# One graph-attention layer: the fetch of the transposed probabilities issued one step later, with three places in HBM

**Profiler page.** The page is one execution under the profiler, slowest core; times in us unless marked ns, Lnnn a source line. Parts: engine busy times, 40 slices in busy tenths (PEclk is TensorE's granted clock), DMA queues, the critical chain, the costliest instruction groups (busy, mean ns, idle before and its releaser), DMA issues.

```text
span 1155.7 us, 37772 instructions
## 1 busy us (share of the span) xinstructions
PE 1109.8 (96%) x12288; PEld 1024.0 (89%) x12288; DVE 1047.6 (91%) x4228; ACT 887.5 (77%) x3845; POOL 828.7 (72%) x1161
## 2 busy tenths in 40 slices
PE   5799999999999999999999999999999999999985
PEld 4699998999998898999999999988989999999974
DVE  3898998999998999999999999998999999999893
ACT  3787777888887787888887877877877888888871
POOL 4576776777776776877777867867777777778661
PEclk9999999999999999999999999999999999999996
DMA  5367777778777767778777777777777777677775
GB/s 180 103 215 240 245 217 228 259 225 259 235 237 223 246 220 243 252 224 262 226 254 233 228 246 231 230 249 218 240 239 237 234 242 253 221 244 235 232 211 169
DMA packets 149539, 265.28 MB, mean 230 GB/s; under 512 B 16480, under 2 KB 132960, under 8 KB 149344
## 3 DMA queue, kind: packets, MB, share of 16 engines
q1 hardware_dynamic: 130912, 162.19, 43.9%
q10 hardware_dynamic: 18432, 100.67, 28.0%
HBM read 136.97 MB, written 125.83 MB: 227 GB/s over the span
## 4 chain that ended last, share of the span: by engine, by line
PE 56%; DVE 14%; ACT 9%; DMA 9%; issue 5%; SPq 5%; ACTq 1%; POOL 1%; POOLq 0%; DVEq 0%
PE ps_turn L347 42%; DMA aside<-turned 9%; ACT probs L495 7%; DVE scores L595 7%; PE ps_scores L395 6%; PE ps_turn L410 5%; SPq L201 3%; DVE turned L612 3%; PE ps_turn L360 3%; ACT qk_t L472 2%; DVE o_lo L634 2%; DVE out_rows L644 1%; SPq L182 1%; DMA x_in<-in_x 1%; ACTq L507 1%
## 5 line engine op out<-in xcount | busy, mean ns | idle before, releaser
L495 ACT ACTIVATE probs<-scores,minus_max 128x128 f32<-128x128 f32 x1536 | 597.7, 394 | 127.8 <-DVE minus_max L595 127.8
L276 POOL TENSOR_TENSOR probs<-probs,factor 128x512 f32<-128x512 f32 x384 | 389.3, 1042 | 290.4 <-DVE factor L627 285.1
L595 DVE CUSTOM_DVE_ANT_0 scores<-ps_scores,adj_in 128x128 f32<-128x128 f32 x1536 | 333.5, 286 | 4.6 <-PE ps_scores L395 4.5
L495 ACT ACTIVATION_READ_ACCUMULATOR probs<-scores,minus_max 128x1 f32 x1536 | 295.5, 192 | 0.0
L612 DVE STREAM_TRANSPOSE turned<-probs 128x1536 f32<-128x1536 f32 x128 | 226.5, 1769 | 2.7 <-POOL probs L276 2.7
L604 DVE TENSOR_REDUCE max_abs<-scores 128x12 f32<-128x1536 f32 x128 | 221.7, 1732 | 0.0
L472 ACT ACTIVATE qk_t<-ps_turn 128x256 f32<-128x256 f32 x384 | 142.2, 370 | 41.4 <-DMA aside<-turned 23.8
L347 PE MATMUL ps_turn<-h_hi,w_q_hi 128*128 128x256 f32 x576 | 168.7, 293 | 4.8 <-DVE h_lo L582 4.3
L347 PE MATMUL ps_turn<-h_hi,w_k_hi 128*128 128x256 f32 x576 | 167.5, 291 | 5.2 <-DVE h_lo L582 4.9
L347 PE MATMUL ps_turn<-h_hi,w_q_lo 128*128 128x256 f32 x576 | 162.5, 282 | 0.0
L347 PE MATMUL ps_turn<-h_lo,w_q_hi 128*128 128x256 f32 x576 | 162.5, 282 | 0.0
(11 more groups left out here) (50 smaller groups left out, 2359.4 us busy)
## 6 DMA issues: line engine op xcount, KB each, us to landing
aside<-turned SPq DMA_DIRECT2D x512, 192.0 KB, 3.9
attn_t<-aside ACTq DMA_DIRECT2D x128, 768.0 KB, 4.8
x_in<-in_x SPq DMA_DIRECT2D x128, 192.0 KB, 4.5
out_rows_dram<-out_rows SPq DMA_DIRECT2D x128, 192.0 KB, 3.9
adj_in<-in_adj SPq DMA_DIRECT2D x128, 64.0 KB, 3.6
w_q<-in_L_gnn_Wq SPq DMA_DIRECT2D x1, 576.0 KB, 6.5
w_k<-in_L_gnn_Wk SPq DMA_DIRECT2D x1, 576.0 KB, 7.6
w_v<-in_L_gnn_Wv SPq DMA_DIRECT2D x1, 576.0 KB, 8.6
```

The source lines that it names most:

```text
L276: nc.gpsimd.tensor_tensor(probs[:, b, of, :], probs[:, b, of, :], factor[:, b, of].unsqueeze(2).to_broadcast([128, quads, nodes]), ALU.mul ...
L495: last = nc.scalar.activation(probs[:, b, h, :], scores[:, b, h // quads, h % quads, :], ACT.Exp, scale=-1.0, bias=minus_max[:, b, h // qu ...
L595: last = nc.vector.tensor_tensor_reduce(out=scores[:, graph % 2, t, j, :], in0=ps_scores[j][:, t * nodes:(t + 1) * nodes], in1=adj_in[:, p ...
```

**Starting point.**

| before | |
|---|---|
| median of 3 runs | 1154.52 us (1151.03 to 1157.67) |
| the profiled execution | 1157.52 us, its span 1155.7 us |
| TensorE (PE) busy | 1109.8 us, 96% |
| DVE busy | 1047.6 us, 91% |
| ACT busy | 887.5 us, 77% |
| POOL busy | 828.7 us, 72% |
| matmuls | 12,288 |
| four transfers `turned` to `aside`, each 192 KB | median 3.9 us from issue to landing |
| one transfer `aside` to `attn_t`, 768 KB | median 4.8 us from issue to landing |
| ACT idle ahead of the copy of q and k, put down to `turned` to `aside` | 23.8 us, 22 times |

**Computes.**

```python
h = jnp.maximum(_layernorm(x, axis=-1), 0.0)
q = (h @ Wq.T).reshape(B, N, NUM_HEADS, HEAD)
k = (h @ Wk.T).reshape(B, N, NUM_HEADS, HEAD)
v = (h @ Wv.T + bv).reshape(B, N, NUM_HEADS, HEAD)
a = jnp.einsum('bnhd,bmhd->bhnm', q, k) * SCALE + adj[:, None, :, :]
pad_mask = jnp.all(a == 0, axis=-1)
a = jnp.where(pad_mask[..., None], -jnp.inf, a)
a = jnp.nan_to_num(jax.nn.softmax(a, axis=-1))
o = jnp.einsum('bhnm,bmhd->bnhd', a, v).reshape(B, N, HIDDEN)
return x + o @ Wo.T + bo
```

**Modification.** The fetch of a graph is issued one step later, as the second thing in ACT's step (behind the last exponential of the graph before, ahead of the rounding of o), and no longer between the exponentials. The places in HBM become three, and the waits that guard them follow: the write of a graph waits for the fetch of the graph three before it, and the transposition for the write of the graph two before it, as until now.

```diff
--- before.py
+++ after.py
@@ -16,6 +16,7 @@
 
 X_RING = 12
 V_RING = 8
+ASIDE_RING = 3
 EPS = 1e-5
 DMA = 16
 
@@ -112,7 +113,7 @@
         o_lo = sb("o_lo", [2, tiles, nodes], F32R)
 
         aside = [nc.dram_tensor(f"aside{n}", [128, HEADS * nodes], F32, kind="Internal").ap()
-                 for n in range(2)]
+                 for n in range(ASIDE_RING)]
         ps_scores = [ctx.enter_context(nc.psum_tensor(f"ps_scores{j}", [128, 512], F32))
                      for j in range(quads)]
         ps_turn = [ctx.enter_context(nc.psum_tensor(f"ps_turn{n}", [128, 512], F32))
@@ -124,7 +125,7 @@
         s_x = [sem(f"s_x{s}") for s in range(X_RING)]
         s_adj = [sem(f"s_adj{s}") for s in range(RING)]
         s_stored = [sem(f"s_stored{s}") for s in range(RING)]
-        s_aside = [sem(f"s_aside{s}") for s in range(2)]
+        s_aside = [sem(f"s_aside{s}") for s in range(ASIDE_RING)]
         s_moved = [sem(f"s_moved{s}") for s in range(2)]
 
         s_blank = sem("s_blank")
@@ -192,14 +193,15 @@
                 sp.dma_start(rows(out, graph), out_rows[:, place, :]).then_inc(s_stored[place], DMA)
 
             def put_aside(graph):
-                b = graph % 2
+                place = graph % ASIDE_RING
                 sp.wait_ge(s_turned, graph + 1)
 
-                wait(sp, s_moved[b], DMA * (graph // 2))
-                places = aside[b].rearrange("(j a) (i f) -> i a j f", j=squares, i=squares)
+                if there(graph - ASIDE_RING):
+                    sp.wait_ge(s_moved[(graph - ASIDE_RING) % 2], landed(graph - ASIDE_RING, 2))
+                places = aside[place].rearrange("(j a) (i f) -> i a j f", j=squares, i=squares)
                 for i in range(squares):
-                    sp.dma_start(places[i], turned[i * SQUARE:(i + 1) * SQUARE, b, :, :, :].rearrange(
-                        "a j h n -> a j (h n)")).then_inc(s_aside[b], DMA)
+                    sp.dma_start(places[i], turned[i * SQUARE:(i + 1) * SQUARE, graph % 2, :, :, :].rearrange(
+                        "a j h n -> a j (h n)")).then_inc(s_aside[place], DMA)
 
             def step(s):
                 if there(s + 3):
@@ -501,11 +503,12 @@
 
             def fetch(graph):
                 b = graph % 2
-                act.wait_ge(s_aside[b], squares * landed(graph, 2))
+                place = graph % ASIDE_RING
+                act.wait_ge(s_aside[place], squares * landed(graph, ASIDE_RING))
 
                 wait(act, s_av, graph - 1)
                 act.dma_start(attn_t[:, b, :, :, :].rearrange("p i h n -> p (i h n)"),
-                             aside[b]).then_inc(s_moved[b], DMA)
+                             aside[place]).then_inc(s_moved[b], DMA)
 
             def round_o(s):
                 graph = s + AHEAD["av"]
@@ -519,6 +522,8 @@
                 pair_ahead = there(first_of(s) + PAIR)
                 if there(s - 1):
                     exponentials(s - 1, (11,))
+                if there(s - 3):
+                    fetch(s - 3)
                 if there(s - 4):
                     round_o(s)
                 if there(s + 1):
@@ -531,8 +536,6 @@
                     copy_qk(s, 0)
                 if there(s):
                     exponentials(s, range(1, 7))
-                if there(s - 2):
-                    fetch(s - 2)
                 if pair_ahead:
                     copy_qk(s, 1)
                 if there(s):
@@ -608,7 +611,8 @@
                 b = graph % 2
                 dve.wait_ge(s_attn, tiles * (graph + 1))
 
-                wait(dve, s_aside[b], squares * DMA * (graph // 2))
+                if there(graph - 2):
+                    dve.wait_ge(s_aside[(graph - 2) % ASIDE_RING], squares * landed(graph - 2, ASIDE_RING))
                 nc.vector.transpose(turned[:, b, :, :, :].rearrange("p j h n -> p h j n"),
                                     probs[:, b, :, :].rearrange("p h (j n) -> p h j n", j=squares)
                                     ).then_inc(s_turned, 1)
```

**Outcome.** Change in run time: -1.2%.

| | before | after |
|---|---|---|
| median (6 runs each) | 1154.87 us (1150.07 to 1157.67) | 1138.99 us (1136.74 to 1140.45) |
| the profiled execution, its span | 1157.52 us, 1155.7 us | 1139.07 us, 1137.3 us |

The medians differ by 15.9 us, 1.4%. The ratio taken over the runs is 0.9879, with a 95% interval from 0.9851 to 0.9906, which is 10.9 to 17.2 us less; it isn't the quotient of the two medians, which is 0.9862.

What follows compares the result with a forecast made beforehand. The prediction took TensorE to bound settled stretches at 8.48 us a graph, with about 17 us lost through ACT's wait at the fetch; 14 won gives 1154.5 - 14 = 1140.5, say 1141 us, between 1133 and 1153.

Steps and rivals of the forecast that it cites:

- The bound: Settled stretches: TensorE paces at 8.48 us a graph; about 17 us lost between 100 and 1100 us, 14 counted as won.
- should have landed several microseconds earlier: At the next step's begin, the transfer of that graph to HBM is already done, so ACT doesn't stop.
- The time left for the fetch: From issue ahead of the rounding of o to the attention product: 7.6 us; median landing 4.8 us leaves 2.8 us.
- The rival: Fetch shares with four newer transfers, lands after 8.3 us; every second graph waits 0.7 us; about 1185 us; slower: 0.13.
- Start and end: The kernel's beginning and finish, taken as unchanged by the change.

**Why the prediction was right, and where it was not.**

**The main cause.** Before, ACT stopped in the middle of its exponentials until the write of the transposed probabilities had landed, because the fetch that follows the write stood there: 22 times, 23.8 us in all. The exponentials behind the stop came late, then DVE, which waited 56.4 us for them in all, then the next transposition and the next write, which came late in turn: a loop over two steps, 17.06 us where it was read, that was now and then longer than the two steps of TensorE (16.96 us). The change takes ACT's stop out of it. Four more kernels show this, on a chip on which the kernel before took 1149.18 us. With nothing but that wait put back into the changed kernel, it took 1178.5 us, more than before the change; with the third place in HBM alone, 1154.05 us, 1.0031 of the time before; with the fetch moved and only two places, 1140.69 us; with the fetch left where it was in the order of the graphs, but handed to SP, which then waits 49.7 us for the same write, 1139.65 us. So it is neither the place nor a later fetch by itself that gains, but that ACT no longer stops in mid-step.

**The bound, right.** The prediction read from the trace that TensorE's settled pace is 8.48 us a graph and that 1000 us held 11,125 matmuls, 17 us short of it. After the change the same stretch holds 11,312, which is that pace throughout, and 16.5 us are won in it. The prediction counted 14 of the 17 as won; the runs differ by 15.9 us. That TensorE was busy for 993 of those 1000 us would have told of 7 us at most: the count of matmuls is the measure, not the busy time.

**The write "should have landed several microseconds earlier", so ACT doesn't stop: right in the outcome, too large in the time.** The prediction expected the write to be long done when ACT comes to the fetch at its new place. Between 100 and 1100 us it landed only 1.9 us before the rounding of o that follows the fetch in the program (median; 0.45 to 3.35 us), and 82 of 118 fetches went out at the moment it landed, where before all 116 did. So ACT's issuing part still stands at the wait. In the program the fetch is a step later; in time, hardly: it was issued 6.4 us after the start of the latest attention product before (median), and 7.1 us after it now. ACT issues ahead of its engine: the fetch at 526.85 came 2.3 us ahead of the rounding of o that follows it in the program. What the change really moved is the work that ACT's engine holds while the issuing part stands at the wait: now the copy of q and k, three exponentials, and then a rounding that waits for TensorE anyway (0.47 us in that step). Before, nothing behind the seventh exponential could be handed over. So the engine stops for the write three times in that stretch, 2.8 us in all, in place of 22 times and 23.8 us.

**The time left for the fetch, too small in the median, about right at the least.** The prediction gave it 7.6 us, reckoned from the rounding of o, and by the median landing of 4.8 us a slack of 2.8 us. Measured between 100 and 1100 us from issue to the attention product that reads it, the median is 9.45 us and the least 7.4 us; the landing took 5.6 us in the median and up to 7.8 us. The slack is 3.7 us in the median, but the closest fetch landed only 0.2 us ahead of its reader. That none came late is in part luck: the prediction's reckoning by the median landing doesn't show it.

**The rival, half right.** The forecast of a slower kernel was that the fetch would share the transfer engines with the writes of the next graph and land late. It does run beside writes for longer, 5.2 us of its way in the median against 2.5 us before, and both became slower: the write's landing went from 3.9 to 5.4 us and the fetch's from 4.8 to 5.6 us. That fits the sharing, which no run isolated. The Trainium skill, "DMA: Bandwidth & Descriptors", section "Issuing engines are not separate DMA queues", says that transfers issued by different engines run on the same 16 engines and interleave; the trace agrees, as the fetch takes 5.6 us from ACT's queue and 5.7 us from SP's. But no attention product waited for a fetch, if only by 0.2 us in the closest case.

**Start and end, taken as unchanged.** The profiled spans differ by 18.4 us and the stretch in the middle by 16.5 us, so about 2 us fell outside it, in one profile each. Their cause was not looked for; the medians differ by 15.9 us.

**What to carry to other kernels.**

A wait for a transfer costs by who stands at it: put it into the queue of an engine that has slack, or behind as much work of a busy engine as can be handed over first. Look for such a loop where a busy engine's copies or activations wait for a DMA in the trace, even if the total is small (23.8 us here, in a kernel that lost 17 us), and judge the loss by the count of matmuls against the settled pace. A slower transfer that nobody waits for is no loss: here the writes took 1.5 us more and the kernel gained 15.9 us. How near it is to being waited for is told by the smallest slack, not by the median.

**What the runs showed of the hardware.**

ACT's issuing part is ahead of its engine by eight instructions in the step shown: at 526.85 an exponential had just begun, and behind it the engine still ran eight rows, the reads of the accumulator counted, before the rounding. The Trainium skill, "Advanced Engine Details and Errata", section "Engine Queue Depths", gives 8 for ScalarE on trn2; the trace of after agrees where the fetch was not held back by the write itself. Of the 27 fetches between 100 and 1100 us that went out more than 0.25 us after their write had landed, 23 had eight rows behind them and the others nine or ten. With the wait put back between the exponentials, ten rows stood there in 92 of 113 steps and eleven in 16. If every row is an entry of that queue, this doesn't agree with 8; what counts as an entry no run here shows. Either way a DMA issue placed in ACT's program can go out some 2 us before its place in the order of the exponentials (1.9 us ahead of the rounding in the median), and a wait in front of it is free for about as long.

The runs of the kernel before spread by 21.6 us on the chip of the four kernels above (25 runs; 16.8 us without the slowest one), and those with the fetch moved or handed to SP by 4.0 and 4.6 us (10 runs each). That would suit a loop that is entered by chance, but the kernel with the third place alone has ACT's stop too and spread by only 5.1 us (10 runs); this is left open.
